# Two layer norms moved from ScalarE to VectorE operations with row scalars

## The chip, the cores and the metric

The kernel runs on one core of one Trainium2 chip. The metric is device microseconds of that core for one execution. A core has TensorE (matrix products), VectorE (DVE), ScalarE (ACT), GpSimd (POOL) and SyncE (SP); each works through its own queue in order, and they wait for each other through semaphores.

## The reference, cut to what matters

One block of a transformer on `x` of 2 x 2048 tokens of 128 features: a modulated layer norm, gated attention with a quadratic part inside groups of 64 tokens and a linear part over the sequence, a residual sum with a second norm behind the attention, and a mixture of 8 experts of which each token takes 2.

```python
def _layernorm(x, eps=1e-05):
    return (x - mean(x)) / sqrt(var(x) + eps)          # over the 128 features

h = _layernorm(x) * (1 + ca) + sa                       # norm 0
a = attention(ln(h, ln1_w, ln1_b), ...)                 # norm 1 (ln inside), heads, gate, Wo
x = x + ga * (ln(a @ Wo.T + bo) * ln2_w + ln2_b)        # norm 2: the "third" one
h = _layernorm(x) * (1 + cb) + sb                       # norm 3
x = x + gb * experts(h)                                 # routing, 8 experts, 2 per token
```

`ga` is a row of 128 per batch row, so `ga * ln2_w` and `ga * ln2_b` are too (`ln2w`, `ln2b` in the kernel).

## The kernel before, in words

Tokens are handled in 8 units of 512 (u = 0 to 7), a unit being T = 4 tiles of 128 tokens (partitions) by 128 features. Units 0 to 3 are the first batch row, 4 to 7 the second. Everything is float32. Up to about 235 us the kernel works through the units; behind that come the loop over 71 blocks of expert rows and a closing sum.

The first part is ordered by hand. The string `SCHEDULE` (lines 74 to 111) lists steps as `name.unit`; every engine walks the same list (`order()`, line 64) and takes the steps that are its own, in that order. So a step's place in the list is its place in its engine's queue, and a step that waits holds up what stands behind it on its engine.

A layer norm i (0 to 3) of unit u takes these steps:

- on VectorE `variance(i, src, u)` (line 559): four `bn_stats`, four `bn_aggr` into `mv` (mean and variance of each row), then two operations of 128x4: `minus` = -mean (line 568) and `var` = variance + eps (line 569). Step names: `stats_x` (i = 0), `stats_u` (1), inside `bias_y` (2), `stats_x2` (3).
- on GpSimd `inverse_root(i, u)` (line 362): `rstd` = var to the power -0.5, then `nmr` = minus * rstd. Step names: `root_x`, `root_u`, `root_y`, `root_x2`.
- on ScalarE `normalise` (line 428): four activations of 128x128 that compute rstd * x + nmr, with a scale and a bias of one number per row. Step names: `norm_x`, `norm_u`, `norm_y`, `norm_x2`.

Around norm 0: GpSimd's `modulate_x` (lines 385 to 392) multiplies and adds two rows of the modulation, `shift_x` (line 395) adds `ln2b` to x, and `stats_u` then takes the statistics of norm 1. `mod_gates.0` (line 523) is done once, on VectorE, and makes `ln2w` and `ln2b` from the modulation, whose second half ScalarE copies from PSUM (`copy_mod(1)`, line 449, behind norm_x.0).

Around norm 2: `bias_y` (line 620) adds bo to the attention's projection, giving `y`, and takes its statistics. `norm_y` writes `yn` from `y` on ScalarE. `weigh_y` (line 709) multiplies `yn` by `ln2w`, `add_y` (line 714) adds the result to x; each is one VectorE operation of 128x512. `stats_x2` and norm 3 follow, then `scale_h`, `shift_h`, TensorE's `turn_h` and `logits`, VectorE's `choose` and `rows` (which expert, which row), and GpSimd's `scatter_a` and `scatter_b` (line 371), 8 indirect DMAs a unit that send the rows to the experts' buffer. When all 64 have landed, the expert loop begins.

Of the other steps these are spoken of: `turn_z` and `project_qk`, `project_a`, `project_b` (TensorE; the last two use one bank of PSUM and wait for ScalarE's `gate_a` and `gate_b` to empty it), `silu_qk`, `silu_v` (ScalarE), `bias_a`, `bias_b` (VectorE, values out of PSUM), `rotate` (VectorE, three operations), `lin_kv` (TensorE) and `sum_lkv` (VectorE), `square` and `gated` (VectorE, before and behind `attend` on TensorE).

Of the kernel before, what the change touches and what calls it, by code (L numbers as in the profile page):

```python
# [74 lines left out]
stats_x.0 stats_x.1 root_x.0 root_x.1 norm_x.0 mod_gates.0 modulate_x.0 norm_x.1 modulate_x.1 stats_u.0  # L75
shift_x.0 stats_x.2 root_u.0 stats_u.1 shift_x.1 norm_u.0 stats_x.3 root_u.1 turn_z.0 root_x.2 z_columns.0
norm_u.1 project_qk.0 root_x.3 norm_x.2 turn_z.1 project_a.0 silu_qk.0 stats_x.4 modulate_x.2 bias_a.0 shift_x.2
gate_a.0 rotate.0 z_columns.1 project_b.0 root_x.4 norm_x.3 stats_u.2 turn_lin_k.0 gate_b.0 modulate_x.3
project_qk.1 lin_k.0 bias_b.0 quad_k.0 stats_x.5 silu_v.0 scores.0 silu_qk.1 root_u.2 stats_u.3 project_a.1
root_x.5 square.0 root_u.3 gate_a.1 norm_u.2 bias_a.1 project_b.1 shift_x.3 rotate.1 norm_u.3 lin_kv.0 turn_z.2  # L80
sum_lkv.0 bias_b.1 quad_k.1 turn_lin_k.1 gate_b.1 lin_k.1 z_columns.2 scores.1 silu_v.1 project_qk.2 square.1
norm_x.4 lin_kv.1 turn_z.3 silu_qk.2 sum_lkv.1 modulate_x.4 stats_x.6 project_a.2 bias_a.2 shift_x.4 gate_a.2
stats_u.4 z_columns.3 project_b.2 root_x.6 norm_x.5 rotate.2 root_u.4 project_qk.3 gate_b.2 modulate_x.5
norm_u.4 bias_b.2 turn_lin_k.2 stats_x.7 project_a.3 silu_qk.3 shift_x.5 stats_u.5 turn_z.4 root_x.7 bias_a.3
gate_a.3 rotate.3 root_u.5 silu_v.2 project_b.3 z_columns.4 lin_k.2 quad_k.2 turn_lin_k.3 bias_b.3 gate_b.3
lin_k.3 silu_v.3 lin_kv.2 sum_lkv.2 quad_k.3 lin_kv.3 sum_lkv.3 norm_u.5 attend.0 norm_x.6 modulate_x.6 norm_x.7
turn_z.5 gated.0 scores.2 z_columns.5 shift_x.6 project_out.0 stats_u.6 modulate_x.7 square.2 project_qk.4
bias_y.0 root_u.6 silu_qk.4 shift_x.7 stats_u.7 project_a.4 root_y.0 norm_u.6 rotate.4 attend.1 root_u.7
norm_y.0 bias_a.4 quad_k.4 weigh_y.0 gate_a.4 add_y.0 norm_u.7 turn_lin_k.4 gated.1 project_b.4 lin_k.4
stats_x2.0 scores.3 gate_b.4 bias_b.4 root_x2.0 project_out.1 square.3 silu_v.4 norm_x2.0 lin_kv.4 bias_y.1  # L90
attend.2 scale_h.0 root_y.1 sum_lkv.4 shift_h.0 norm_y.1 turn_z.6 gated.2 scores.4 z_columns.6 weigh_y.1
project_out.2 square.4 turn_h.0 add_y.1 project_qk.5 bias_y.2 h_columns.0 logits.0 silu_qk.5 choose.0 root_y.2
project_a.5 stats_x2.1 places.0 lean.0 project_qk.6 norm_y.2 rotate.5 root_x2.1 gate_a.5 silu_qk.6 project_b.5
rows.0 turn_lin_k.5 bias_a.5 scatter_a.0 turn_z.7 norm_x2.1 weigh_y.2 attend.3 bias_b.5 add_y.2 lin_k.5 quad_k.5
# [969 lines left out]
```

## Time and profile before

| what | us |
|---|---|
| median of 3 runs | 426.48 |
| lowest and highest | 425.29 and 426.60 |
| span of the profiled execution (its first to its last instruction) | 425.1 |
| median less that span | 1.4 |
| TensorE busy in the span | 297.7 (70%) |
| VectorE busy | 280.3 (66%) |
| GpSimd busy | 227.1 (53%) |
| ScalarE busy | 163.9 (39%) |

The profiled execution has no device time of its own beside its span; 425.1 is the value to which the runs' 425.29 to 426.60 compare. Busy times are sums over the whole span and mix stages with different limits. A row of a timeline gives start, duration, engine, line, operation, what it writes and reads, the shape and the count of operations merged; a bracket at its end gives the idle time before it and who ended it.

### The profile page before, as it was taken

How to read it: one execution, taken by the hardware profiler on the slowest of the kernel's cores; microseconds unless marked ns; L12 is line 12 of the kernel's file. 1: busy time of each engine (PE TensorE's matmuls, PEld its weight loads, DVE VectorE, ACT ScalarE, POOL GpSimd, SP SyncE). 2: the span in 40 equal slices, each digit the busy share in tenths (PEclk: the TensorE clock that was granted, in tenths of full speed). 3: DMA queues.
4: the chain of work that ended last, by engine and by line, in shares of the span. 5: the costliest groups of instructions: out<-in, count | busy, mean ns of one | idle time of the engine just before them, and what ended most of it. 6: DMA issues, size and time to landing. Idle time of an engine off the chain costs nothing.

```text
span 425.1 us, 8405 instructions
## 1 busy us (share of the span) xinstructions
PE 297.7 (70%) x2056; PEld 251.4 (59%) x2057; DVE 280.3 (66%) x1164; ACT 163.9 (39%) x309; POOL 227.1 (53%) x243
## 2 busy tenths in 40 slices
PE   3167887989997996822320599988989889899000
PEld 2034453778664696821320498988989889888000
DVE  1968684698987788886563156755755656566392
ACT  2368979384956223323200223333334233322000
POOL 4777383831372666777777034544445345445272
PEclk9759998999998999865555589999999999999655
...
GB/s 259 412 384 275 2 2 0 2 0 2 2 46 6 41 38 28 25 45 33 46 63 91 45 64 57 67 57 64 59 57 74 53 57 66 61 56 23 230 289 74
DMA packets 29544, 34.57 MB, mean 81 GB/s; under 512 B 4669, under 2 KB 23744, under 8 KB 29136
## 3 DMA queue, kind: packets, MB, share of 16 engines
q1 hardware_dynamic: 25200, 25.77, 18.9%
...
q8 instruction: 9, 0.15, 0.1%
...
## 4 chain that ended last, share of the span: by engine, by line
PE 45%; DVE 16%; issue 13%; POOL 12%; DVEq 4%; ACT 4%; DMA 3%; POOLq 1%; SPq 0%; ACTq 0%
PE bank L975 14%; PE bank L983 13%; POOL to_experts L376 8%; PE bank L895 3%; DVEq L803 3%; PE bank L872 2%; POOL rstd L365 2%; PE bank L877 2%; PE bank L915 2%; PE bank L968 2%; PE bank L917 2%; DVE stats L563 2%; DVE v L825 1%; PE bank L883 1%; DVE gate L825 1%
## 5 line engine op out<-in xcount | busy, mean ns | idle before, releaser
L412 POOL DMA_INDIRECT from_experts<-y,dest x71 | 69.3, 976 | 92.0 <-DVE y L796 90.8
L376 POOL DMA_INDIRECT to_experts<-hx,target x64 | 67.9, 1060 | 34.3 <-issue 19.4
L975 PE MATMUL bank<-zT,qa 128*128 128x128 f32 x568 | 79.2, 284 | 9.3 <-DVE zT L777 8.5
L975 PEld LDWEIGHTS bank<-zT,qa 128*128 128x128 f32 x568 | 71.5, 198 | 12.4 <-DVE zT L777 9.7
L983 PE MATMUL bank<-w_s,qb 128*128 x568 | 76.5, 278 | 0.4
L507 ACT ACTIVATE qb<-bank 128x512 f32<-128x512 f32 x71 | 42.4, 597 | 87.7 <-PE bank L975 87.4
L983 PEld LDWEIGHTS bank<-w_s,qb 128*128 128x128 f32 x568 | 69.8, 194 | 2.1 <-issue 2.0
L365 POOL TENSOR_TENSOR rstd<-var,half 128x4 f32<-128x4 f32 x32 | 34.8, 1087 | 32.3 <-DVE var L569 32.2
L774 DVE COPY qa<-w_s 128x512 f32 x71 | 30.0, 422 | 21.0 <-issue 19.0
L777 DVE COPY zT<-bank 128x128 f32<-128x128 f32 x71 | 20.6, 291 | 27.7 <-PE bank L968 27.7
L796 DVE TENSOR_SCALAR y<-bank,weight 128x128 f32<-128x128 f32 x71 | 24.9, 351 | 19.8 <-PE bank L983 19.5
L968 PE MATMUL bank<-con,go 128*128 128x128 f32 x71 | 19.8, 279 | 18.5 <-DMA go<-to_experts 18.5
L915 PE MATMUL bank<-headsT,lkv 128*128 128x128 f32 x128 | 25.0, 277 | 0.5 <-DVE lkv L701 0.5
L917 PE MATMUL bank<-att,v 128*128 128x128 f32 x128 | 24.7, 275 | 0.0
L872 PE MATMUL bank<-zT,wg_s 128*128 128x512 f32 x32 | 18.3, 656 | 7.7 <-ACT gate L464 5.0
L507 ACT ACT_TABLE_LOAD x8 | 10.3, 1283 | 33.7 <-PE bank L975 33.7
L968 PEld LDWEIGHTS bank<-con,go 128*128 128x128 f32 x71 | 10.4, 147 | 18.5 <-issue 18.5
L925 PE MATMUL bank<-wo_s,go 128*128 128x128 f32 x128 | 19.3, 314 | 2.1 <-DVE go L617 2.0
L431 ACT ACTIVATE hx<-X,nmr,rstd 128x128 f32<-128x128 f32 x32 | 13.2, 483 | 19.4 <-POOL nmr L368 19.4
L915 PEld LDWEIGHTS bank<-headsT,lkv 128*128 128x128 f32 x128 | 19.5, 192 | 1.5 <-DVE lkv L701 1.0
L925 PEld LDWEIGHTS bank<-wo_s,go 128*128 128x128 f32 x128 | 18.1, 225 | 3.4 <-DVE go L617 2.9
L932 PE MATMUL bank<-con,hx 128*128 128x128 f32 x32 | 6.5, 337 | 19.3 <-DVE hx L728 19.3
...
## 6 DMA issues: line engine op xcount, KB each, us to landing
...
```

The lines of the kernel that those rows point to most:

```text
L365: pool.tensor_tensor(rstd[:, i, u % 2, :], var[:, i, u % 2, :], half[:], ALU.pow)\
L376: pool.indirect_dma_start(out=to_experts, out_offset=bass.IndirectOffsetOnAxis(ap=target[:, u, t, k:k + 1], axis=0), in_=hx[:, T * u + t, ...
L412: pool.indirect_dma_start(out=from_experts, out_offset=bass.IndirectOffsetOnAxis(ap=dest[:, k:k + 1], axis=0), in_=yb[:, k, :], in_offset= ...
L507: act.activation(hid[:, k % 2, :], p_hid[k % 2][:, :], ACT.Gelu).then_inc(hid_ready, 1)
L774: dve.tensor_copy(w1_b[:, k % 2, :], w1_s[:, bass.ds(e, 1), :].rearrange("p e f -> p (e f)"))\
L872: pe.matmul(p_gate[:, :], wg_s[:, P * e:P * e + P], zT[:, u % 2, :], start=True, stop=True)\
L915: pe.matmul(tile, lkv[:, b, P * e:P * e + P], headsT[:, u % UB, P * t:P * t + P], start=True, stop=False)
L917: last = pe.matmul(tile, v[:, u % UB, t, P * e:P * e + P], att[:, u % 2, t, :], start=False, stop=True)
L925: last = pe.matmul(p_wo[:, P * t:P * t + P], go[:, u % 2, e, P * t:P * t + P], wo_s[:, e, :], start=(e == 0), stop=(e == EB - 1))
L968: pe.transpose(p_x[k % 2][:, 0:P], xb[:, k, 0:D], ident).then_inc(x_turned, 1)
L975: last = pe.matmul(p_hid[k % 2][:, P * f:P * f + P], w1_b[:, k % 2, P * f:P * f + P], xT[:, k % 2, :], start=True, stop=True)
L983: last = pe.matmul(p_y[k % 2][:, 0:D], hid[:, k % 2, P * f:P * f + P], w2_s[:, bass.ds(e, 1), f, :].rearrange("p e d -> p (e d)"), start=( ...
```

## The change

For norm 0, `norm_x` leaves ScalarE. VectorE does it with four operations of 128x128, one per tile, that subtract the mean and multiply by rstd, both taken as one number per row. `norm_x` keeps its place in the list, which is now its place in VectorE's queue. For norm 2, `norm_y` disappears from the list. `weigh_y` becomes four three-operand operations (y - mean) * ln2w, and `add_y` four of yn * rstd + x; `yn` is only single-buffered now. For both norms `minus` and `nmr` are no longer made. The second half of the modulation is copied by ScalarE at the head of `norm_u.0`, with nothing before it in the queue. The list is otherwise the same, step for step (385 entries, before 393).

```diff
--- before.py
+++ after.py
@@ inverse_root, GpSimd
                     .then_inc(rstd_ready[i], 1)
+                if i in (0, 2):
+                    return
                 pool.wait_ge(rstd_ready[i], u + 1)
@@ ScalarE
-                if step == "norm_x":
-                    after(act, z_ready, u - 1)
-                    normalise(0, xn[:, u % 2], tiles(u), u, xn_ready)
+                if step == "norm_u":
                     if u == 0:
                         copy_mod(1)
                         act.wait_ge(proj_in, 64)
-                elif step == "norm_u":
                     after(act, z_turned, u - 1)
                     normalise(1, z[:, u % 2], xn[:, u % 2], u, z_ready)
...
-                elif step == "norm_y":
-                    after(act, x2_ready, u - 1)
-                    normalise(2, yn[:, u % 2], y[:, u % 2], u, yn_ready)
@@ variance, VectorE
-                after(dve, (xn_ready, z_ready, yn_ready, h2n_ready)[i], u - 1)
+                after(dve, (xn_ready, z_ready, x2_ready, h2n_ready)[i], u - 1)
...
-                dve.tensor_scalar(minus[:, i, u % 2, :], mv[:, i, u % 2, :, 0], -1.0, None, ALU.mult)
+                if i in (1, 3):
+                    dve.tensor_scalar(minus[:, i, u % 2, :], mv[:, i, u % 2, :, 0], -1.0, None, ALU.mult)
@@ bias_out, VectorE
-                after(dve, yn_ready, u - 1)
+                after(dve, x2_ready, u - 1)
@@ VectorE
+                elif step == "norm_x":
+                    after(dve, z_ready, u - 1)
+                    dve.wait_ge(rstd_ready[0], u + 1)
+                    for t in range(T):
+                        last = dve.tensor_scalar(xn[:, u % 2, t, :], X[:, T * u + t, :], mv[:, 0, u % 2, t, 0:1],
+                                                 rstd[:, 0, u % 2, t:t + 1], ALU.subtract, ALU.mult)
+                    last.then_inc(xn_ready, 1)
...
                 elif step == "weigh_y":
-                    dve.wait_ge(yn_ready, u + 1)
                     dve.wait_ge(gates_known, 1)
-                    dve.tensor_tensor(yn[:, u % 2], yn[:, u % 2], ln2w[:, u // UB:u // UB + 1, :].to_broadcast([P, T, D]),
-                                      ALU.mult).then_inc(yw_ready, 1)
+                    after(dve, x2_ready, u)
+                    for t in range(T):
+                        last = dve.scalar_tensor_tensor(out=yn[:, t, :], in0=y[:, u % 2, t, :], scalar=mv[:, 2, u % 2, t, 0:1],
+                                                        in1=ln2w[:, u // UB, :], op0=ALU.subtract, op1=ALU.mult)
+                    last.then_inc(yw_ready, 1)
                 elif step == "add_y":
                     dve.wait_ge(yw_ready, u + 1)
                     dve.wait_ge(x_shifted, u + 1)
-                    dve.tensor_tensor(tiles(u), tiles(u), yn[:, u % 2], ALU.add).then_inc(x2_ready, 1)
+                    dve.wait_ge(rstd_ready[2], u + 1)
+                    for t in range(T):
+                        last = dve.scalar_tensor_tensor(out=X[:, T * u + t, :], in0=yn[:, t, :], scalar=rstd[:, 2, u % 2, t:t + 1],
+                                                        in1=X[:, T * u + t, :], op0=ALU.mult, op1=ALU.add)
+                    last.then_inc(x2_ready, 1)
```

The start of the list, which the prediction follows closest:

```
stats_x.0 stats_x.1 root_x.0 root_x.1 norm_x.0 mod_gates.0 modulate_x.0 norm_x.1 modulate_x.1 stats_u.0 shift_x.0
stats_x.2 root_u.0 stats_u.1 shift_x.1 norm_u.0 stats_x.3 root_u.1 turn_z.0 root_x.2 z_columns.0 norm_u.1
```

## Rows read from the trace of the kernel before

**Rows 1.** The stage table: stretch, length, busy PE, PEld, DVE, ACT, POOL, clock, DMA

```profile
79.00:102.00 23.00, 21.67 (x149) 17.50 (x148) 20.66 (x76) 14.54 (x31) 10.35 (x13) 1.00 0.00 1
...
102.00:116.00 14.00, 13.66 (x80) 9.67 (x80) 13.33 (x63) 10.22 (x21) 3.04 (x5) 1.00 0.00 1
...
172.00:235.00 63.00, 19.53 (x120) 16.98 (x118) 39.65 (x206) 12.31 (x32) 47.52 (x50) 0.58 0.16 52
```

**Rows 2.** The chain of waits: start, us, what

```profile
21.39 1.02 POOL rstd L365
...
37.26 1.15 issue
...
160.00 1.66 ACT yn L431 x4
```

**Rows 3.** Groups of instructions by form: busy us, mean ns of one

```profile
L717 DVE TENSOR_TENSOR X<-X,yn 128x512 f32<-128x512 f32 x8 | 5.5, 686 | 0.1
...
L563 DVE BATCH_NORM_STATS2 stats<-X 128x6 f32<-128x128 f32 x64 | 13.8, 278 | 4.0 <-ACT xn L431 3.9
...
L787 DVE SCALAR_TENSOR_TENSOR weight<-is_first,go 128x1 f32<-128x1 f32 x71 | 15.6, 219 | 2.5
```

**Rows 4.** VectorE's timeline at the start

```profile
12.57 0.29 DVE L520 TENSOR_SCALAR mod<-mod 128x256 f32<-128x256 f32 x1 [0.39 <-ACT mod L439]
...
13.90 1.37 DVE L533 TENSOR_SCALAR go<-go 128x512 f32<-128x512 f32 x1
...
15.30 2.77 DVE L536 SCALAR_TENSOR_TENSOR mod<-go 128x256 f32<-128x256 f32 x2
...
18.10 1.37 DVE L541 TENSOR_TENSOR ln2w<-mod,row 128x256 f32<-128x256 f32 x1
...
19.73 0.86 DVE L563 BATCH_NORM_STATS2 stats<-xn 128x6 f32<-128x128 f32 x4
```

**Rows 5.** GpSimd's timeline

```profile
19.95 1.27 POOL L398 TENSOR_TENSOR X<-X,ln2b 128x512 f32<-128x512 f32 x1 [0.76 <-DVE ln2b L541]
...
37.20 1.26 POOL L391 TENSOR_TENSOR xn<-xn,mod 128x512 f32<-128x512 f32 x1
...
74.48 1.26 POOL L388 TENSOR_TENSOR xn<-xn,mod 128x512 f32<-128x512 f32 x1 [6.99 <-ACT xn L431]
...
79.61 1.27 POOL L391 TENSOR_TENSOR xn<-xn,mod 128x512 f32<-128x512 f32 x1
```

**Rows 6.** VectorE's timeline behind the start

```profile
37.22 1.27 DVE L568 TENSOR_SCALAR minus<-mv 128x4 f32<-128x4 f32 x1
...
68.46 0.69 DVE L575 TENSOR_TENSOR v<-bank,row 128x512 f32<-128x512 f32 x1 [1.40 <-PE bank L877]
...
78.65 1.29 DVE L617 TENSOR_TENSOR go<-bank,gate 128x512 f32<-128x512 f32 x2 [3.93 <-PE bank L917]
...
81.16 0.17 DVE L568 TENSOR_SCALAR minus<-mv 128x4 f32<-128x4 f32 x1
...
161.69 0.69 DVE L712 TENSOR_TENSOR yn<-yn,ln2w 128x512 f32<-128x512 f32 x1 [0.61 <-ACT yn L431]
```

**Rows 7.** GpSimd's timeline in its scatters

```profile
176.35 1.50 POOL L376 DMA_INDIRECT to_experts<-hx,target  x1 [0.30 <-issue]
...
177.87 1.05 POOL L365 TENSOR_TENSOR rstd<-var,half 128x4 f32<-128x4 f32 x1
...
179.00 0.20 POOL L368 TENSOR_TENSOR nmr<-minus,rstd 128x4 f32<-128x4 f32 x1
```

**Rows 8.** The timelines of ScalarE and TensorE around 91 us

```profile
90.22 0.69 ACT L464 ACTIVATE gate<-bank,col 128x512 f32<-128x512 f32 x1
...
91.01 1.10 PE L872 MATMUL bank<-zT,wg_s 128*128 128x512 f32 x2 [1.12 <-issue]
...
94.29 1.06 ACT L468 ACTIVATE v<-v 128x1024 f32<-128x1024 f32 x1 [1.11 <-DVE v L575]
...
95.66 1.91 PE L895 MATMUL bank<-v,lin_k 128*32 128x256 f32 x8
```

More of the change, by code:

```diff
@@ L74 @@
 SCHEDULE = """
[L75 to L94, printed above, removed]
@@ L110 @@
[L110 removed]
+stats_x.0 stats_x.1 root_x.0 root_x.1 norm_x.0 mod_gates.0 modulate_x.0 norm_x.1 modulate_x.1 stats_u.0 shift_x.0
+stats_x.2 root_u.0 stats_u.1 shift_x.1 norm_u.0 stats_x.3 root_u.1 turn_z.0 root_x.2 z_columns.0 norm_u.1
+project_qk.0 root_x.3 norm_x.2 turn_z.1 project_a.0 silu_qk.0 stats_x.4 modulate_x.2 bias_a.0 shift_x.2 gate_a.0
+rotate.0 z_columns.1 project_b.0 root_x.4 norm_x.3 stats_u.2 turn_lin_k.0 gate_b.0 modulate_x.3 project_qk.1 lin_k.0
@@ new lines @@
+bias_b.0 quad_k.0 stats_x.5 silu_v.0 scores.0 silu_qk.1 root_u.2 stats_u.3 project_a.1 root_x.5 square.0 root_u.3
+gate_a.1 norm_u.2 bias_a.1 project_b.1 shift_x.3 rotate.1 norm_u.3 lin_kv.0 turn_z.2 sum_lkv.0 bias_b.1 quad_k.1
+turn_lin_k.1 gate_b.1 lin_k.1 z_columns.2 scores.1 silu_v.1 project_qk.2 square.1 norm_x.4 lin_kv.1 turn_z.3
+silu_qk.2 sum_lkv.1 modulate_x.4 stats_x.6 project_a.2 bias_a.2 shift_x.4 gate_a.2 stats_u.4 z_columns.3 project_b.2
+root_x.6 norm_x.5 rotate.2 root_u.4 project_qk.3 gate_b.2 modulate_x.5 norm_u.4 bias_b.2 turn_lin_k.2 stats_x.7
@@ new lines @@
+project_a.3 silu_qk.3 shift_x.5 stats_u.5 turn_z.4 root_x.7 bias_a.3 gate_a.3 rotate.3 root_u.5 silu_v.2 project_b.3
+z_columns.4 lin_k.2 quad_k.2 turn_lin_k.3 bias_b.3 gate_b.3 lin_k.3 silu_v.3 lin_kv.2 sum_lkv.2 quad_k.3 lin_kv.3
+sum_lkv.3 norm_u.5 attend.0 norm_x.6 modulate_x.6 norm_x.7 turn_z.5 gated.0 scores.2 z_columns.5 shift_x.6
+project_out.0 stats_u.6 modulate_x.7 square.2 project_qk.4 bias_y.0 root_u.6 silu_qk.4 shift_x.7 stats_u.7
+project_a.4 root_y.0 norm_u.6 rotate.4 attend.1 root_u.7 bias_a.4 quad_k.4 weigh_y.0 gate_a.4 add_y.0 norm_u.7
@@ new lines @@
+turn_lin_k.4 gated.1 project_b.4 lin_k.4 stats_x2.0 scores.3 gate_b.4 bias_b.4 root_x2.0 project_out.1 square.3
+silu_v.4 norm_x2.0 lin_kv.4 bias_y.1 attend.2 scale_h.0 root_y.1 sum_lkv.4 shift_h.0 turn_z.6 gated.2 scores.4
+z_columns.6 weigh_y.1 project_out.2 square.4 turn_h.0 add_y.1 project_qk.5 bias_y.2 h_columns.0 logits.0 silu_qk.5
+choose.0 root_y.2 project_a.5 stats_x2.1 places.0 lean.0 project_qk.6 rotate.5 root_x2.1 gate_a.5 silu_qk.6
+project_b.5 rows.0 turn_lin_k.5 bias_a.5 scatter_a.0 turn_z.7 norm_x2.1 weigh_y.2 attend.3 bias_b.5 add_y.2 lin_k.5
@@ new lines @@
+quad_k.5 scale_h.1 gate_b.5 rotate.6 silu_v.5 z_columns.7 scatter_b.0 lin_kv.5 project_a.6 gated.3 quad_k.6
+stats_x2.2 project_qk.7 gate_a.6 bias_a.6 root_x2.2 shift_h.1 project_out.3 silu_qk.7 sum_lkv.5 turn_lin_k.6
+bias_y.3 turn_h.1 lin_k.6 norm_x2.2 scores.5 rotate.7 root_y.3 project_b.6 h_columns.1 logits.1 scale_h.2 choose.1
+gate_b.6 quad_k.7 project_a.7 bias_b.6 lean.1 square.5 silu_v.6 places.1 gate_a.7 rows.1 lin_kv.6 project_b.7
+bias_a.7 scatter_a.1 sum_lkv.6 gate_b.7 bias_b.7 turn_lin_k.7 shift_h.2 lin_k.7 silu_v.7 weigh_y.3 turn_h.2 add_y.3
```

30 lines of the change are left out of this document (12 added, 18 removed).

## Prediction

> **What bounds the kernel now.** I read the stage table first [rows 1]. Behind 235 us, in the expert loop and the closing sum, nothing is touched: those 190 us stay. In front of that, TensorE (21.67 of 23 us) and VectorE (20.66) are both nearly full from 79 to 102 us, VectorE (13.33 of 14) from 102 to 116, and from 172 to 235 GpSimd is the busiest (47.52 of 63), with its scatters. ScalarE, which the change relieves, is nowhere the fullest.
>
> Second, the chain of waits [rows 2] says who sets the pace inside a stage: at the start GpSimd's rstd of unit 0's second norm, at 37.26 a stall of 1.15 us on VectorE, and so on over TensorE and VectorE to the scatters. Of the 16 normalisations that leave ScalarE it holds two: unit 0's xn at the very start and unit 4's yn at 160.00. So the relief is worth those two places and a few waits behind ScalarE's order, while what VectorE gains in work lies on the path wherever VectorE is full.
>
> Third, prices [rows 3, 4, 6] and the places where VectorE meets GpSimd [rows 4 to 6].
>
> **Prices.** A two-tensor operation of 128x512 takes 0.686 us, a 128-wide statistics operation 0.278 [rows 3]: 1.06 ns an element, 0.135 us for 128. A three-operand operation with a row scalar takes 0.219 at 128x1 [rows 3], so the new one at 128 wide takes 0.354. Four statistics operations of 0.278 take 0.86 together [rows 4]: each starts some 0.09 before the one in front ends. So a new one occupies 0.265 and four 1.06, where the single 128x512 occupied 0.60: each of weigh_y and add_y costs VectorE +0.46. Bounds: 0.13 each, the 128x1 row (four 0.52, a gain of 0.08), and 0.354, no overlap (+0.82). I take the middle, the only one with the right width.
>
> The two-scalar, one-tensor operation of norm_x is not in the trace. A one-tensor operation takes 0.17 at 4 elements [rows 6] and 0.29 at 256 [rows 4], 0.5 ns an element: 0.219 + 0.067 = 0.285, occupying 0.20, four 0.80. Bounds: 0.13 each (0.52) and 0.265, the other slope (1.06). ScalarE spent 1.66 on such a step [rows 2]. A dropped `minus` frees VectorE for 0.08. A dropped nmr frees GpSimd for 0.28: rstd ends at 178.92, nmr at 179.20 [rows 7].
>
> The Trainium skill (VectorE: DVE Perf Modes, the section on the TRN2 errata) gives SBUF operations a fixed cost per instruction, 58 cycles plus one per element, which speaks against splitting a 512-wide operation in four. By it four take 0.78 us, +0.18 a step instead of my +0.46, an estimate; the rows carry a larger fixed part.
>
> **The start, units 0 and 1.** norm_x.0 now stands on VectorE in front of mod_gates, which began at 12.57 after 0.39 of idle time [rows 4]. Less one `minus` and the overlap, norm_x.0 starts at 12.02 and ends its share at 12.82: mod_gates starts 0.25 late. From 13.90 on four of its operations alternated with four GpSimd multiplications and took 1.37 to 1.39 [rows 4] instead of 0.41 (256 wide, by the slope): 3.9 us of stall. norm_x.1 is now behind mod_gates, so GpSimd has only modulate_x.0, two multiplications, to run beside it: half the stall, -1.95. mod_gates ends at 19.73 + 0.25 - 1.95 = 18.03, norm_x.1 at 18.9, and modulate_x.1, twice 1.3 us, runs to 21.6. Queued behind it on GpSimd stand shift_x.0 (before at 19.95 [rows 5]) and root_u.0 (before at 21.39 [rows 2], now 23.0), and norm_u.0, turn_z.0 and all projections wait for that: **+1.6**, on the chain. That ScalarE copies the second modulation 1.5 us earlier gives nothing, since VectorE is busy until 12.
>
> norm_x.2 falls where VectorE waited for ScalarE's xn: nothing lost. norm_x.3 stands between rotate.0 and stats_u.2, on the chain: **+0.8**. Behind it `minus` at 37.22 took 1.27 [rows 6], as it met the second multiplication of modulate_x.3 [rows 5]. Now norm_x.3 itself releases modulate_x.3, and 1.3 us of statistics bring the small operations to just where its first multiplication gives way to the second. Stalled again or not is open, 0 or -1.2; I take **-0.6**. norm_x.4, .6 and .7 lie in waits of VectorE for TensorE (3.93 us at 78.65 [rows 6]) and cost nothing. norm_x.5 pushes rotate.2 and .3 by 0.8 in a full stretch, but the wait of 1.40 at 68.46 [rows 6] takes it up; without that cover it would cost 0.8.
>
> norm_x.6 must wait for sum_lkv.3 on VectorE, done at 74.72, so modulate_x.6 starts at 75.6, before 74.48, and the second multiplication of modulate_x.7 at 80.7, before 79.61 [rows 5]. Then it covers 81.16, where the small operations of stats_u.6 stand on the chain [rows 6]: 0 or +0.8, I take **+0.4**.
>
> **79 to 116 us.** norm_y.0 no longer stands before gate_a.4 on ScalarE. project_b.4 (91.01, TensorE idle for 1.12) starts just as that gate ends (90.22 + 0.69) [rows 8], so it goes 0.9 earlier. But lin_kv.4 (95.66) also needs silu_v.4, which ends at 95.35 and waits for VectorE [rows 8]. VectorE there carries weigh_y.0 and add_y.0, +0.92, less a wait of 0.22 and one `minus`: +0.6. So the 0.9 is taken back, and past the cover of 0.3 it is **+0.3**. From 102 to 115 VectorE has no idle time: weigh_y.1 and add_y.1 less one `minus`, **+0.8**. That moves the first scatter.
>
> **116 to 172 us.** Eight scatters, then a ScalarE norm. norm_y.3's absence frees a gate before project_a.7, but 0.4 us at most get past silu_v.6, and the chain runs through root_x2.3 behind the scatters: nothing. From 153 to 172 VectorE is full but for 0.61 us of wait for yn [rows 6]. That goes; weigh_y.4 and add_y.4 bring +0.92; two `minus` go, -0.16: **+0.15**. The new wait of add_y for rstd is hidden, rstd being done some 5 us before.
>
> **172 to 235 us.** GpSimd paces itself. nmr of y.6 and y.7 go: **-0.56**. VectorE's +0.92 a unit is covered: rows.4 was done 1.7 us and rows.5 2.4 us before their scatters.
>
> **Sum.** 1.6 + 0.8 - 0.6 + 0.4 + 0.3 + 0.8 + 0.15 - 0.56 = +2.9. The profiled span of 425.1 becomes 428.0; the median of the runs, 426.5, lies 1.4 above that span, and becomes **429.4 us**.
>
> **The rivals.** *Waits win* (faster): a row scalar operation occupies 0.13 us. Then the start costs 1.1, norm_x.3 0.52, the stall of 1.2 goes, 79 to 116 us give -0.46 and -0.24, 153 to 172 -0.93, GpSimd -0.56: -1.8, **424.7 us**. It decides from an occupancy of about 0.18 downwards. For it: the 128x1 row. Against it: no 128-wide row of two passes comes near. Chance 0.17.
>
> *ScalarE's order pays* (no change): prices as forecast, but the 0.9 of gate_a.4 comes through (1.2 better than my +0.3), the stall at 37.22 goes in full (0.6) and none comes at 81 (0.4): +0.7, **427.2 us**. For it: TensorE's idle 1.12 ends with a ScalarE gate [rows 8]. Against it: the 0.3 of cover. Chance 0.22.
>
> *Full slope and contention* (slower still): norm_x 1.06, a y step +0.72, both stalls hit: 1.6 + 0.5 + 1.06 + 0.8 + 0.84 + 1.36 + 0.67 - 0.56 = +6.3, and a scatter more stretched by add_y, 1.50 at 176.35, some 0.5 longer than its neighbours [rows 7], +0.5: **433.3 us**. Against it: VectorE's cover in the last stage. Chance 0.15.
>
> The Trainium skill (SBUF — State Buffer, Who interferes with whom) has VectorE's second port pair as an exclusive lock shared with GpSimd, taken by one-tensor operations in their two-port mode and, against GpSimd reads, by two-tensor ones. By that rule norm_x blocks and is blocked, as in the last rival. The trace agrees on the stalls of `minus`.
>
> That the change does not shorten a norm's own chain is not likely, as 1.66 of ScalarE and 0.28 of GpSimd leave it; the question is who waited.
>
> **How the numbers follow.** Forecast 0.46, rivals 0.17, 0.22, 0.15. A measurement of this kernel tells 0.3%, 1.3 us, from no change. Faster: nearly all of the first rival, 0.16. Within: the second and the forecast's lower edge, 0.25. Slower: 0.59. The range, 424.7 to 432.8, leaves out the far half of the first and of the last rival.
>
> **What would show it.** Right: the first rstd of root_u at 23.0 instead of 21.39, the first scatter 3 us later, VectorE never idle for yn, 0.28 us less between a y rstd and the next scatter, the expert loop as before. Wrong: four new operations in other than 1.06 or 0.80 us, the start no later, or a later stage that gives the delay back.

## The result and the profile after

The changed kernel takes 429.1 us (median of 8 runs, 427.9 to 430.9) where before takes 425.6 us beside it (8 runs): ratio 1.0084, 95% interval 1.0063 to 1.0106. It is slower by 3.5 us; 429.4 us, +2.9, was forecast. That the two absolute times lie within 0.3 us is in part luck: the forecast was built on the median of 3 runs of before, 426.5, which is 0.9 above that of the 8. The profiled execution has a span of 428.2 us against 425.1. From here on a difference in us against before is (ratio - 1) x 425.6.

The engines' line of the changed kernel's page: busy us, share of the span, instructions.

```profile
PE 297.1 (69%) x2056; PEld 250.3 (58%) x2057; DVE 296.1 (69%) x1228; ACT 139.8 (33%) x245; POOL 224.3 (52%) x227
```

ScalarE lost 24 us of work, VectorE got 16. The stage table of the changed kernel, columns as in [rows 1]:

```profile
79.00:102.00 23.00, 20.23 (x135) 15.96 (x134) 22.37 (x73) 11.16 (x22) 12.72 (x13) 1.00 0.00 1
102.00:116.00 14.00, 13.13 (x90) 10.54 (x91) 12.23 (x54) 4.82 (x8) 2.38 (x2) 1.00 0.00 1
172.00:235.00 63.00, 22.21 (x138) 19.52 (x134) 46.43 (x248) 9.69 (x24) 46.27 (x48) 0.58 0.15 48
```

The cuts are those of before while the work has moved some 5 us later, so a line mixes in a bit of the stage ahead. It still shows that from 79 to 102 us VectorE (22.37 of 23) is now the fuller one, ahead of TensorE (20.23), where before it was the other way round [rows 1].

Prices, the groups by form of the changed kernel (busy us, mean ns of one):

```profile
L682 DVE TENSOR_SCALAR xn<-X,mv,rstd 128x128 f32<-128x128 f32 x32 | 11.8, 435 | 1.1 <-POOL rstd L363 1.0
...
L715 DVE SCALAR_TENSOR_TENSOR yn<-y,mv,ln2w 128x128 f32<-128x128 f32 x32 | 9.2, 348 | 0.1
...
L723 DVE SCALAR_TENSOR_TENSOR X<-yn,rstd,X 128x128 f32<-128x128 f32 x32 | 9.1, 348 | 0.1
```

The y part costs what was forecast: 0.348 us each (0.354), four in 1.13 (forecast 1.06 occupied, and an end 0.09 later). norm_x (L682) does not: the mean of 0.435 holds stalls, and undisturbed four take 1.11 us and not 0.80 plus the overlap. The Trainium skill (VectorE: DVE Perf Modes, its section on the TRN2 errata) makes four of the y operations 0.78 us, an estimate from its fixed cost per instruction; the same section of the Trainium skill says that this cost is too low for a single operation. The measured 1.13 disagrees with the 0.78, and the measurement decides.

The start. VectorE's timeline in the changed kernel, against [rows 4]:

```profile
12.28 1.11 DVE L682 TENSOR_SCALAR xn<-X,mv,rstd 128x128 f32<-128x128 f32 x4
13.31 0.29 DVE L514 TENSOR_SCALAR mod<-mod 128x256 f32<-128x256 f32 x1
...
14.63 1.37 DVE L527 TENSOR_SCALAR go<-go 128x512 f32<-128x512 f32 x1
16.04 1.70 DVE L530 SCALAR_TENSOR_TENSOR mod<-go 128x256 f32<-128x256 f32 x2
...
18.45 1.11 DVE L682 TENSOR_SCALAR xn<-X,mv,rstd 128x128 f32<-128x128 f32 x4
```

And GpSimd's, against [rows 5]:

```profile
13.47 2.25 POOL L388 TENSOR_TENSOR xn<-xn,mod 128x512 f32<-128x512 f32 x1
...
19.64 1.26 POOL L388 TENSOR_TENSOR xn<-xn,mod 128x512 f32<-128x512 f32 x1 [2.52 <-DVE xn L682]
...
23.42 1.02 POOL L363 TENSOR_TENSOR rstd<-var,half 128x4 f32<-128x4 f32 x1
```

The gates (`mod_gates.0`) run from 13.31 to 18.45, 5.14 us where before they took 7.16 (12.57 to 19.73 [rows 4]): 2.02 us of their stalls went, 1.95 forecast. But norm_x.1 stands behind them, GpSimd waits 2.52 us for it, and the rstd on the chain [rows 2] starts at 23.42 instead of 21.39.

Further on, VectorE behind the start, against [rows 6]:

```profile
36.86 1.11 DVE L682 TENSOR_SCALAR xn<-X,mv,rstd 128x128 f32<-128x128 f32 x4
...
39.20 0.17 DVE L563 TENSOR_SCALAR minus<-mv 128x4 f32<-128x4 f32 x1
...
77.08 0.42 DVE L703 SCALAR_TENSOR_TENSOR lkv<-bank,lkv 32x256 f32<-32x256 f32 x1 [2.27 <-PE bank L903]
77.53 5.16 DVE L682 TENSOR_SCALAR xn<-X,mv,rstd 128x128 f32<-128x128 f32 x8
82.72 1.29 DVE L612 TENSOR_TENSOR go<-bank,gate 128x512 f32<-128x512 f32 x2
...
85.23 0.17 DVE L563 TENSOR_SCALAR minus<-mv 128x4 f32<-128x4 f32 x1
```

and what GpSimd does beside the row of 5.16 us:

```profile
78.73 1.30 POOL L388 TENSOR_TENSOR xn<-xn,mod 128x512 f32<-128x512 f32 x1 [8.06 <-DVE xn L682]
80.11 1.27 POOL L391 TENSOR_TENSOR xn<-xn,mod 128x512 f32<-128x512 f32 x1
```

The `minus` that took 1.27 at 37.22 [rows 6] takes 0.17 at 39.20; none of these small operations stalls at 85. Instead norm_x.6 and norm_x.7, eight operations of together some 2.1 us, take 5.16: norm_x.6 releases modulate_x.6, and norm_x.7 stands beside that work. VectorE's row merges the two norms; GpSimd's first multiplication waits for norm_x.6 and starts at 78.73, so norm_x.6 took no more than 1.2 us and the other 4.0 are norm_x.7's. The gated.0 behind them (L612) starts with no idle time, where before VectorE had waited 3.93 us for it [rows 6].

### The profile page after: what moved, and what is told of

Read it like the earlier page. It is cut to its first block, busy times and chain, and to the rows that moved or that the text cites. A ratio compares the mean times of both kernels' runs of the same rounds, so it can differ in the third digit from the quotient of the medians.

```text
span 428.2 us, 8382 instructions
## 1 busy us (share of the span) xinstructions
PE 297.1 (69%) x2056; PEld 250.3 (58%) x2057; DVE 296.1 (69%) x1228; ACT 139.8 (33%) x245; POOL 224.3 (52%) x227
## 4 chain that ended last, share of the span: by engine, by line
PE 32%; DVE 14%; issue 4%; DVEq 4%; POOL 2%; DMA 2%; ACT 1%; POOLq 0%; SPq 0%
PE bank L983 14%; PE bank L991 13%; DVEq L811 3%; PE bank L976 2%; POOL to_experts L376 2%; PE bank L946 2%; DVE v L833 1%; DVE gate L833 1%; DVE stats L557 1%; DVE yn L715 1%; PE bank L940 1%; PE bank L933 1%; DMA v<-from_experts 1%; DVE top_i L633 1%; DVE X L723 1%
## 5 line engine op out<-in xcount | busy, mean ns | idle before, releaser
L412 POOL DMA_INDIRECT from_experts<-y,dest x71 | 69.1, 974 | 91.3 <-DVE y L804 89.5
L983 PE MATMUL bank<-zT,qa 128*128 128x128 f32 x568 | 78.6, 282 | 9.1 <-DVE zT L785 8.0
L376 POOL DMA_INDIRECT to_experts<-hx,target x64 | 66.7, 1043 | 32.8 <-issue 17.6
L983 PEld LDWEIGHTS bank<-zT,qa 128*128 128x128 f32 x568 | 70.9, 196 | 12.1 <-DVE zT L785 9.3
L782 DVE COPY qa<-w_s 128x512 f32 x71 | 29.8, 420 | 20.9 <-issue 18.9
L388 POOL TENSOR_TENSOR xn<-xn,mod 128x512 f32<-128x512 f32 x8 | 11.1, 1393 | 24.8 <-DVE xn L682 24.8
L933 PE MATMUL bank<-wo_s,go 128*128 128x128 f32 x128 | 17.9, 298 | 3.4 <-DVE go L612 3.3
L431 ACT ACTIVATE hx<-X,nmr,rstd 128x128 f32<-128x128 f32 x32 | 13.2, 482 | 21.4 <-POOL nmr L368 21.4
```

Source lines behind the costliest of these rows:

```text
L376: pool.indirect_dma_start(out=to_experts, out_offset=bass.IndirectOffsetOnAxis(ap=target[:, u, t, k:k + 1], axis=0), in_=hx[:, T * u + t, ...
L412: pool.indirect_dma_start(out=from_experts, out_offset=bass.IndirectOffsetOnAxis(ap=dest[:, k:k + 1], axis=0), in_=yb[:, k, :], in_offset= ...
L782: dve.tensor_copy(w1_b[:, k % 2, :], w1_s[:, bass.ds(e, 1), :].rearrange("p e f -> p (e f)"))\
L933: last = pe.matmul(p_wo[:, P * t:P * t + P], go[:, u % 2, e, P * t:P * t + P], wo_s[:, e, :], start=(e == 0), stop=(e == EB - 1))
L983: last = pe.matmul(p_hid[k % 2][:, P * f:P * f + P], w1_b[:, k % 2, P * f:P * f + P], xT[:, k % 2, :], start=True, stop=True)
```

## Where the time went

Starts read from the timelines of the two kernels, us; the last column is the growth of the difference from line to line.

| point | before | after | difference | growth |
|---|---|---|---|---|
| bias_b.0 on VectorE | 38.48 | 39.35 | +0.87 | +0.87 |
| sum_lkv.0 | 47.37 | 49.89 | +2.52 | +1.65 |
| sum_lkv.3 | 74.30 | 77.08 | +2.78 | +0.26 |
| gated.0 | 78.65 | 82.72 | +4.07 | +1.29 |
| gated.2 | 101.38 | 105.70 | +4.32 | +0.25 |
| first scatter | 115.98 | 121.11 | +5.13 | +0.81 |
| first scatter of unit 3 | 172.42 | 177.32 | +4.90 | -0.23 |
| end of the last scatter | 233.46 | 237.93 | +4.47 | -0.43 |
| end of the span | 425.1 | 428.2 | +3.1 | -1.4 |

Three things in this table have to be told apart from the change's own work. The first is where an execution begins: unit 0's first rstd, ahead of all that the change moves, starts at another time in each execution (GpSimd in before, in the changed kernel and in the run nmr_kept, whose code is the changed kernel's up to 89 us and which is described below):

```profile
8.29 1.04 POOL L365 TENSOR_TENSOR rstd<-var,half 128x4 f32<-128x4 f32 x1 [3.46 <-DVE var L569]
```

```profile
8.49 1.04 POOL L363 TENSOR_TENSOR rstd<-var,half 128x4 f32<-128x4 f32 x1 [3.66 <-DVE var L564]
```

```profile
7.24 1.04 POOL L363 TENSOR_TENSOR rstd<-var,half 128x4 f32<-128x4 f32 x1 [2.41 <-DVE var L564]
```

So 0.20 of the first line's +0.87 is no growth by the change. Times of two kernels are compared best when they are counted from this rstd.

The second is how the early growth is spread. Between bias_b.0 and sum_lkv.0 TensorE's granted clock fell to its lower level. In the changed kernel's windows (columns as [rows 1]):

```profile
42.00:44.00 2.00, 0.28 (x2) 0.00 (x0) 1.88 (x11) 2.00 (x4) 1.89 (x2) 1.00 0.00 0
44.00:46.00 2.00, 1.60 (x4) 1.06 (x5) 1.96 (x4) 2.00 (x6) 1.61 (x2) 0.86 0.00 0
46.00:48.00 2.00, 2.00 (x6) 0.76 (x5) 1.52 (x3) 1.74 (x5) 0.00 (x0) 0.50 0.00 0
```

and in those of nmr_kept:

```profile
42.00:44.00 2.00, 0.13 (x1) 0.00 (x0) 1.88 (x11) 2.00 (x4) 1.90 (x3) 1.00 0.00 1
44.00:46.00 2.00, 1.46 (x5) 0.96 (x6) 1.96 (x4) 2.00 (x6) 1.74 (x3) 1.00 0.00 0
46.00:48.00 2.00, 2.00 (x11) 0.89 (x9) 1.67 (x3) 1.74 (x5) 0.00 (x0) 1.00 0.00 0
```

Both were nearly idle on TensorE from 42 to 44 us; in one the clock then went from 2.4 to 1.2 GHz (1.00 to 0.50) and eight matmuls of lin_kv.0 took 2.77 us, in the other it stayed and they took 1.91. But the changed kernel had gained before what it lost there: its clock had risen earlier (mean granted clock from 30 to 34 us 0.78, in nmr_kept 0.58). Counted from unit 0's first rstd, the four kernels with this code (the changed one, x_only, x_norm_y3_late and nmr_kept) stand level at sum_lkv.3, at 68.6 to 68.7 us, and at gated.0, at 74.2 to 74.4, with the fall of the clock or without it. Before stands there at 66.0 and 70.4. So the +1.65 is not to be taken off the change: it costs 3.9 us up to gated.0 in these two traces, 2.6 of them up to sum_lkv.3 and 1.3 behind it. Against the trace of y_only, whose code up to there is that of before and which stands at 64.7 and 69.1, it is 5.2: one trace of each kernel gives this to within a microsecond or so, no better.

The third is the expert loop. Behind the last scatter the ten other kernels that were profiled took 190.2 to 191.5 us to the end of the span and before took 191.6, with nothing changed there. Some 0.6 of the 1.4 given back is again the clock: the third group of eight L975 matmuls (L983 in the changed kernel) began 12.0 us behind the end of the last scatter in both, but took 1.81 us in before (at 245.48) and 1.19 in the changed kernel (at 249.97), as the clock rose early in it and not at its end; the groups behind it take 1.06 in both. What the rest of the 1.4 is stays open.

In these traces the change so costs 3.9 us up to gated.0 and, by the four lines behind it, +0.25 + 0.81 - 0.23 - 0.43 = +0.4 from there to the end of the scatters: 4.3, of which the loop gave back 1.4. The runs say 3.5.

## The experiments

Of the last two kernels there is one time each, 427.2 and 430.9 us, and they are here for their traces.

| kernel | ratio to before, interval | us against before | root_u.0 | sum_lkv.3 | gated.0 | first scatter | scatters' end |
|---|---|---|---|---|---|---|---|
| before | 1 | 0 | 21.4 | 74.3 | 78.7 | 116.0 | 233.5 |
| the change | 1.0084 [1.0063, 1.0106] | +3.6 | 23.4 | 77.1 | 82.7 | 121.1 | 237.9 |
| x_only | 1.0127 [1.0107, 1.0147] | +5.4 | 23.1 | 76.9 | 82.6 | 119.9 | 238.7 |
| y_only | 0.9998 [0.9970, 1.0027] | -0.1 | 21.0 | 72.3 | 76.7 | 115.1 | 231.6 |
| x67 | 1.0068 [1.0048, 1.0087] | +2.9 | 22.4 | 77.1 | 81.5 | 119.9 | 237.4 |
| gates_late | 1.0026 [1.0002, 1.0050] | +1.1 | 18.3 | 74.1 | 79.7 | 118.1 | 234.5 |
| before_gates_late | 0.9985 [0.9966, 1.0004] | -0.6 | 17.9 | 72.9 | 77.2 | 114.5 | 232.8 |
| y_gates_late | 0.9974 [0.9958, 0.9991] | -1.1 | 18.9 | 72.8 | 77.2 | 115.6 | 232.8 |
| both_moves | 1.0001 [0.9982, 1.0020] | 0.0 | 18.3 | 74.7 | 79.1 | 117.5 | 233.7 |
| x_norm_y3_late | 1.0102 [1.0078, 1.0126] | +4.3 | 22.3 | 76.1 | 81.7 | 119.0 | 236.8 |
| immediates | | | 22.2 | 75.5 | 79.8 | 118.8 | 235.1 |
| nmr_kept | | | 22.2 | 75.9 | 81.6 | 120.0 | 237.7 |

The five columns on the right are starts (the last an end) in one profiled execution each. Unit 0's first rstd started at 8.3 in before, 8.5 in the changed kernel, 8.2 in x_only, 7.6 in y_only, 8.4 in y_gates_late and at 7.2 to 7.5 in the others, and a difference between two rows of a column holds that too.

**The two parts apart.** x_only is the changed kernel with norm_y, weigh_y and add_y as before; y_only is it with norm_x on ScalarE and its nmr again.

The change to the changed kernel for x_only:

```diff
-                if i in (0, 2):
+                if i == 0:
...
+                elif step == "norm_y":
+                    after(act, x2_ready, u - 1)
+                    normalise(2, yn[:, u % 2], y[:, u % 2], u, yn_ready)
```

and for y_only:

```diff
-                elif step == "norm_x":
-                    after(dve, z_ready, u - 1)
...
+                if step == "norm_x":
+                    after(act, z_ready, u - 1)
+                    normalise(0, xn[:, u % 2], tiles(u), u, xn_ready)
```

> Half of the change: norm 0 on VectorE as in the changed kernel, norm 2 as before. Theory (the row scalar norm of the first layer norm is the cost, by its place in the queue and by what it meets on GpSimd): the changed kernel's trace is 4.1 us late at gated.0 of unit 0, where no step of norm 2 has run yet, and gains of some 0.6 come after, so this half alone costs +2.6 us, 428.2. Rival (the eight longer y steps in VectorE's full stages are the cost): at most +1 us, 426.6.

> The other half: norm 2 as in the changed kernel, norm 0 on ScalarE as before. Theory: +0.25 from 79 to 102 us, +0.83 from 102 to 116, +0.24 from 153 to 172 and -0.43 in GpSimd's last stage, the distances read between the two traces: +0.9 us, 426.5. Rival: +2.5 us or more, 428.

The x part alone costs 5.4 us, more than the whole and twice what was expected; the y part alone changes nothing that can be told (-0.1), where +0.9 was expected. So the loss is the first norm's, which the prediction had at +2.2, and the y part, which it had at +0.7, is worth -1.8 once the first norm is on VectorE. The y_only trace shows its balance: from gated.0 to the first scatter 38.4 us (before 37.3, so +1.1, the two terms forecast there), then 55.9 to the first scatter of unit 3 (56.4) and 60.7 to the scatters' end (61.0). Its lead of 2 us at gated.0 is no part of that: its code there is that of before, and 0.7 of the lead stood already at unit 0's first rstd.

**norm_x.6 and .7 away from modulate_x.6.** In x67 they stand in VectorE's waits for lin_kv.2 and .3.

```diff
-lin_k.3 silu_v.3 lin_kv.2 sum_lkv.2 quad_k.3 lin_kv.3
-sum_lkv.3 norm_u.5 attend.0 norm_x.6 modulate_x.6 norm_x.7
+lin_k.3 silu_v.3 lin_kv.2 norm_x.6 sum_lkv.2 quad_k.3 lin_kv.3
+norm_x.7 sum_lkv.3 norm_u.5 attend.0 modulate_x.6
```

> The changed kernel with norm_x.6 moved before sum_lkv.2 and norm_x.7 before sum_lkv.3 in the list, into two waits of VectorE for TensorE of 2.4 and 2.3 us. Theory: in the changed kernel norm_x.7 met modulate_x.6 on GpSimd and the eight operations took 5.16 us instead of 2.1, which made gated.0 1.3 us late; that goes, -1.3 us, 427.8. Rival (gated.0 is late because attend.0 is): no change, 429.1.

```profile
75.01 2.08 DVE L683 TENSOR_SCALAR xn<-X,mv,rstd 128x128 f32<-128x128 f32 x4 [0.86 <-ACT z L432]
77.12 0.42 DVE L704 SCALAR_TENSOR_TENSOR lkv<-bank,lkv 32x256 f32<-32x256 f32 x1
81.47 1.29 DVE L613 TENSOR_TENSOR go<-bank,gate 128x512 f32<-128x512 f32 x2 [3.93 <-PE bank L926]
```

VectorE's timeline in x67: gated.0 waits for TensorE again, 3.93 us as in before, and comes 4.4 us behind sum_lkv.3 (before 4.4, the changed kernel 5.6). So the +1.29 of the table is norm_x.7's stall. The kernel's time moved by 0.7 us, less than the 1.3 expected, and the rows above show why: at its new place norm_x.7 meets GpSimd's work for unit 6 as well, its four operations take 2.08 us instead of 1.11, and sum_lkv.3 behind them starts 3.39 us after sum_lkv.2 instead of 2.69. The move took away 1.3 and brought 0.7. The intervals of the two kernels overlap: shown in the trace, not beyond doubt in the runs.

**The gates later.** gates_late is the changed kernel with mod_gates.0 and the two shifts that need it behind root_x.2, out of norm_x.1's way.

```diff
-stats_x.0 stats_x.1 root_x.0 root_x.1 norm_x.0 mod_gates.0 modulate_x.0 norm_x.1 modulate_x.1 stats_u.0 shift_x.0
-stats_x.2 root_u.0 stats_u.1 shift_x.1 norm_u.0 stats_x.3 root_u.1 turn_z.0 root_x.2 z_columns.0 norm_u.1
+stats_x.0 stats_x.1 root_x.0 root_x.1 norm_x.0 modulate_x.0 norm_x.1 modulate_x.1 stats_u.0 stats_x.2 root_u.0
+stats_u.1 norm_u.0 root_u.1 root_x.2 turn_z.0 mod_gates.0 stats_x.3 z_columns.0 norm_u.1 root_x.3 shift_x.0
+shift_x.1
```

> The changed kernel with mod_gates.0, shift_x.0 and shift_x.1 moved behind stats_u.1 and root_x.2, so that norm_x.1 and modulate_x.1 no longer wait for them. Theory (the queue behind mod_gates makes the start late, and a late start goes through to the end): root_u.0 at about 19.3 us instead of 23.4, of which 2 to 4 us reach the end: 425 to 427. Rival (a later stage has cover, as the loads or TensorE's clock set the pace): 428.5 to 429.5.

before_gates_late and y_gates_late are before and y_only with the same move (in before's list the norm_y steps stay where they are).

> The kernel before, with the gates' nine operations (mod_gates.0) and the two shifts that need them moved behind root_x.2 and stats_x.3. In before they stall beside modulate_x and hold the second norm's statistics of unit 0 from about 16.4 to 19.73 us; with the move its root should start near 18.2 us instead of 21.39, as it does (18.25) in the changed kernel with the same move. Theory A (about 2 us of the change's cost are norm_x.0 and norm_x.1 standing in line with the gates on VectorE at the start; with the gates away the change costs only what is left, some 1.8 us): before with the move 424.9 us, ratio to before 0.999, so 1.8 us under the changed kernel with the move (426.7). Theory B (the start is not where the change costs; the gates' move pays the same 2.4 us in both kernels): 423.0 us, ratio 0.994, 3.7 us under it.

> The y part of the change alone (first norm on ScalarE) with the gates' move of the run above. Theory A (the y part is neutral, and VectorE's first norm is the whole cost): the same as before with the move within 0.7 us, near 425 us. Theory B (the y part pays once the start is quick, because ScalarE then has slack and VectorE is relieved behind): 1 us or more under before with the move. At 423.5 us or less it beats both kernels.

GpSimd in gates_late, and below it in before_gates_late, the rstd of unit 0's second norm:

```profile
18.25 1.02 POOL L364 TENSOR_TENSOR rstd<-var,half 128x4 f32<-128x4 f32 x1
```

```profile
17.92 1.02 POOL L365 TENSOR_TENSOR rstd<-var,half 128x4 f32<-128x4 f32 x1 [0.17 <-DVE var L569]
```

gates_late takes 426.7 us, in the range that its theory gave (425 to 427). With the move the x and y parts together start 0.3 us later than before does and no longer 2.0, and the change costs 1.1 + 0.6 = 1.7 us instead of 3.6. Theory A of before_gates_late had 1.8. So some 1.9 us of the change's cost is norm_x.0 and .1 in one line with the gates; with the three intervals together that is 1.9 give or take 1.6. y_gates_late is 0.5 us under before_gates_late by the ratios, as theory A said, and 0.8 by the medians, and so the y part is near neutral here too. It is the one version whose whole interval lies below before, by 0.3% (424.8 us): little, but it beats both kernels, and it leaves norm_x on ScalarE.

Where this 0.3% sits shows in the granted clock that each run has as a mean over its span. Nine of y_gates_late's twelve runs had 0.865 or 0.866 and took 423.6 to 425.3 us, three had 0.859 and took 425.9 to 426.3. All 29 runs of before beside it had 0.855 to 0.862, with a median of 425.8. At before's clock this version shows no gain. y_only splits in the same way: five runs at 0.866 to 0.869 with 422.2 to 424.4 us, seven at 0.858 or 0.859 with 425.4 to 427.9; and all of x_only's lie low, at 0.849 to 0.855. So a part of these differences seems to go through TensorE's clock; whether the clock is their cause, and for how much, no run tests.

**Both moves.** both_moves has the lines of gates_late, and those of x67.

```diff
-sum_lkv.3 norm_u.5 attend.0 norm_x.6 modulate_x.6 norm_x.7
+norm_x.7 sum_lkv.3 norm_u.5 attend.0 modulate_x.6
```

> The changed kernel with both moves: the gates and their shifts later, and norm_x.6 and norm_x.7 ahead of sum_lkv.2 and sum_lkv.3, so that neither stands beside modulate_x.6. Theory A (the two places are costs of their own and add): 426.7 less 0.8 = 425.9 us, so within 0.3% of the kernel before. Theory B (they overlap: what is won at the start is waited away at the same TensorE steps before 80 us): no better than 426.7 us.

It takes as long as before (1.0001), 0.7 us under gates_late by the medians and 1.1 by the ratios where 0.8 was expected: the two places add, as far as two intervals that overlap can say. With both taken out the change costs nothing that can be told against before, and about 0.6 us against before_gates_late.

**The price of a row scalar.** Here norm_x takes constants: both in the even units, the subtracted one in the odd ones. The mean of the first norm, and in the even units its scale, are so left out of the result; only the time is of interest.

```diff
-                        last = dve.tensor_scalar(xn[:, u % 2, t, :], X[:, T * u + t, :], mv[:, 0, u % 2, t, 0:1],
-                                                 rstd[:, 0, u % 2, t:t + 1], ALU.subtract, ALU.mult)
+                        last = dve.tensor_scalar(xn[:, u % 2, t, :], X[:, T * u + t, :], 0.0,
+                                                 1.0 if u % 2 == 0 else rstd[:, 0, u % 2, t:t + 1],
+                                                 ALU.subtract, ALU.mult)
```

> The changed kernel with norm_x taking constants in place of row scalars: both scalars constants in the even units, the subtracted one a constant and rstd's row scalar in the odd ones, so the first norm's mean, and in the even units its scale, are left out of what is computed. It measures the price. Theory A (a row scalar keeps the operation at one element per cycle): even units as L587 and L612's kind, 128x128 in about 0.21 us and four in 0.8 or less; odd units as the changed kernel's, four in 1.11 us. Theory B (the 0.1 us more than forecast is a fixed cost of an instruction that fetches a scalar per row, and the rate is two elements per cycle): four in 0.8 in the even units and about 0.95 in the odd ones. If the even units also take 1.1, the price has nothing to do with the scalars.

VectorE's timeline of immediates, units 2, 3, 6 and 7:

```profile
27.28 0.63 DVE L682 TENSOR_SCALAR xn<-X 128x128 f32<-128x128 f32 x4 [1.04 <-POOL rstd L363]
...
36.51 0.87 DVE L682 TENSOR_SCALAR xn<-X,rstd 128x128 f32<-128x128 f32 x4
...
75.91 0.63 DVE L682 TENSOR_SCALAR xn<-X 128x128 f32<-128x128 f32 x4
76.46 2.91 DVE L682 TENSOR_SCALAR xn<-X,rstd 128x128 f32<-128x128 f32 x4
```

Its groups by form, of the windows 27 to 28 and 36 to 38 us:

```profile
L682 DVE TENSOR_SCALAR xn<-X 128x128 f32<-128x128 f32 x4 | 0.6, 220 | 1.0 <-POOL rstd L363 1.0
...
L682 DVE TENSOR_SCALAR xn<-X,rstd 128x128 f32<-128x128 f32 x4 | 0.9, 279 | 0.0
```

And the changed kernel's, of the window 28 to 31 us:

```profile
L682 DVE TENSOR_SCALAR xn<-X,mv,rstd 128x128 f32<-128x128 f32 x4 | 1.1, 339 | 1.0 <-POOL rstd L363 1.0
```

0.220, 0.279 and 0.339 us with none, one and two row scalars; four in 0.63, 0.87 and 1.11. Each row scalar adds 0.06 us to this operation at 128x128; whether that is a fixed cost or one that grows with the width was not measured. Theory B was right in kind (it had 0.95 for one scalar, 0.87 came), theory A, the full slope with a row scalar, is out, since it had 1.11 for one: the 0.220 lies on the line of the other one-tensor operations, 0.17 at 4 elements and 0.29 at 256 [rows 4, 6]. And unit 7's four still take 2.91 us beside GpSimd's multiplications. The Trainium skill (SBUF — State Buffer, Who interferes with whom) says of one-tensor operations in their two-port mode that they and GpSimd block each other; with the rate shown here, the trace agrees.

**The product kept.** The changed kernel with GpSimd's nmr product behind the root of y computed again, its result unused.

```diff
-                if i in (0, 2):
+                if i == 0:
                     return
...
-                pool.tensor_tensor(nmr[:, i, u % 2, :], minus[:, i, u % 2, :], rstd[:, i, u % 2, :], ALU.mult)\
+                pool.tensor_tensor(nmr[:, i, u % 2, :], (minus if i != 2 else rstd)[:, i, u % 2, :], rstd[:, i, u % 2, :], ALU.mult)\
```

> The changed kernel with GpSimd's product behind the root of y kept (one 128x4 product in each unit, its result read by nobody). The prediction took 0.56 us off GpSimd's last stage for two such products. From the first scatter of unit 3 to the end of the last scatter the kernels with this product took 61.04 (before), 61.2 (x part alone) and 61.7 us (before with the gates' move), those without it 60.0 to 60.7 (six kernels). Theory A (the products make the difference): 61.0 to 61.7 us here. Theory B (VectorE's or ScalarE's side of the y part makes it): 60.0 to 60.7.

GpSimd in nmr_kept, and below it in the changed kernel, the same place:

```profile
181.34 1.15 POOL L363 TENSOR_TENSOR rstd<-var,half 128x4 f32<-128x4 f32 x1
182.56 0.20 POOL L368 TENSOR_TENSOR nmr<-rstd 128x4 f32<-128x4 f32 x1
183.30 1.03 POOL L376 DMA_INDIRECT to_experts<-hx,target  x1 [0.54 <-issue]
```

```profile
182.74 1.09 POOL L363 TENSOR_TENSOR rstd<-var,half 128x4 f32<-128x4 f32 x1
184.03 1.03 POOL L376 DMA_INDIRECT to_experts<-hx,target  x1 [0.20 <-issue]
...
191.53 1.03 POOL L376 DMA_INDIRECT to_experts<-hx,target  x1 [0.90 <-DVE hx L665]
```

From rstd's start to the next scatter 1.96 us with the product, 1.29 without: it costs 0.67 here, of which the idle time in front of the scatter is 0.34. The whole stage, from the first scatter of unit 3 (176.42) to the end of the last (237.65), takes 61.2 us, in the range of theory A, against 60.6 in the changed kernel. With one execution a kernel that stands on the split over all of them: 61.0 to 62.1 us in the five with the product, 60.0 to 60.7 in the seven without.

**Why the x part alone costs more than both.** x_norm_y3_late is x_only with one step later on ScalarE.

```diff
-rotate.7 root_y.3 project_b.6 h_columns.1 norm_y.3 logits.1 scale_h.2
-choose.1 gate_b.6 quad_k.7
+rotate.7 root_y.3 project_b.6 h_columns.1 logits.1 scale_h.2
+choose.1 gate_b.6 norm_y.3 quad_k.7
```

> The x part alone, with ScalarE's norm_y.3 (1.63 us) moved behind gate_b.6 in the list. The x part alone came out at 430.8 us, 1.7 us over the whole change. In its trace norm_y.3 runs 135.36 to 136.99 ahead of the gate that frees project_b.6's bank, TensorE waits 1.10 us there, its granted clock falls, and lin_kv.6 takes 2.97 us. Theory A (this place is the difference: the whole change has no norm_y on ScalarE, and so not this wait): the wait at project_b.6 shrinks to 0.4 us or less and the time comes to 429.0 to 429.7 us. Theory B (the difference is spread over all eight norm_y, or is elsewhere): within 0.5 us of 430.8.

TensorE in x_only, project_b.6 and lin_kv.6:

```profile
137.66 2.05 PE L879 MATMUL bank<-zT,wg_s 128*128 128x512 f32 x2 [1.10 <-issue]
...
141.55 2.97 PE L902 MATMUL bank<-v,lin_k 128*32 128x256 f32 x8
```

The same in x_norm_y3_late:

```profile
135.56 1.83 PE L879 MATMUL bank<-zT,wg_s 128*128 128x512 f32 x2
...
139.73 1.91 PE L902 MATMUL bank<-v,lin_k 128*32 128x256 f32 x8 [0.42 <-ACT v L467]
```

The wait of 1.10 is gone, and so is the low clock under lin_kv.6. That wait did not make the clock fall, though: it fell here too (0.50 from 136 to 138 us), but was back at 1.00 by 140, where in x_only it stayed at 0.50 until 142. From the first scatter to that of unit 3 the kernel takes 55.7 us instead of 57.6. But its scatters then took 62.1 us instead of 61.2, and the time came to 429.9, 0.9 under x_only and 0.2 above what theory A allowed: both theories missed, A by less. So norm_y.3's place is about one half of the 1.8 us between x_only and the whole change by the medians; the two intervals overlap, and the trace alone shows the mechanism. That the product of above is the rest is argued from its 0.67 us a unit; it was not tried on x_only.

## Why the prediction was right, point by point

The total, +2.9, came out at +3.5, in direction and size, but not by its terms. Up to gated.0 they gave +1.8 (1.6 + 0.8 - 0.6) and the traces 3.9; behind it the trace shows +0.4 up to the end of the scatters where +1.1 was forecast (0.4 + 0.3 + 0.8 + 0.15 - 0.56); and the runs came out 0.8 below the sum of the traces. The split in parts was no better: +2.2 for the x part and +0.7 for the y part, measured alone +5.4 and -0.1. So the closeness of the total is in part luck.

The 1.4 us between span and median, which the forecast adds at its end, is no fixed step either. In the executions that have both numbers the time is 1.8 to 2.1 us longer than the span (430.02 and 428.2 in the changed kernel), so the profiled execution of before took about 427, an estimate from these, and was one of its slower ones.

- **Prices of the y part**: right (0.348 for 0.354).
- **Price of norm_x**: the term was mis-sized. 0.285 took one row scalar in, with the 128x1 row that has one [rows 3], and left the second out; measured 0.339, four in 1.11, so 1.03 us of VectorE for a step and not 0.80.
- **The start, +1.6**: right in mechanism and near in size. Counted from unit 0's first rstd, that of root_u.0 starts at 14.93 or 14.94 us in all five executions with the new start, and at 13.10 in before and 13.38 in y_only: +1.6 to +1.8. That moving the gates takes some 1.9 us of the cost away shows that it reached the end. In the changed kernel's trace 1.1 of it seems to come back at once: bias_a.0 stood at 33.38 before and 34.33 now, and the likely reason is that TensorE's clock rose at about the same moment in both (mean granted clock from 30 to 34 us 0.75 before, 0.78 now), so that the later work found it high: project_a.0 took 1.57 us before and 1.02 now. In x_only, nmr_kept and x_norm_y3_late, with the same code, it did not come back there (27.2 to 27.3 us from the first rstd to bias_a.0, 25.8 in the changed kernel, 25.1 in before), and at sum_lkv.3 all four are level. Of the 2.6 us that are lost there, the start gives 1.8 and norm_x.3 with its stall -0.1; the other 0.8 stays open, and is less than the 1.3 by which before and y_only differ there with the same code.
- **norm_x.3, +0.8, with the stall at 37.22, -0.6**: 1.03 and -1.10. The stall went in full; the middle of two ends was the wrong choice, and the sum by chance near.
- **norm_x.4, .6 and .7 cost nothing; the stall at 81.16, +0.4**: the step that failed. The wait of 3.93 [rows 6] was cover for two steps at their undisturbed price. I let norm_x.6 release modulate_x.6 and did not ask what stood beside that on VectorE, which was norm_x.7: 5.16 us instead of 2.1, and gated.0, which the prediction had on time, 1.29 us late. The stall that I did expect there, of `minus`, did not come.
- **79 to 102, +0.3, and 102 to 116, +0.8**: +0.25 and +0.81. The mechanism of the first stands in the rows below, against [rows 8]: project_b.4's wait of 1.12 us shrank to 0.27, and TensorE waits 1.00 us for silu_v.4 instead, which waits for VectorE.

ScalarE and TensorE in the changed kernel:

```profile
98.87 1.06 ACT L465 ACTIVATE v<-v 128x1024 f32<-128x1024 f32 x1 [2.47 <-DVE v L570]
```

```profile
94.23 1.10 PE L880 MATMUL bank<-zT,wg_s 128*128 128x512 f32 x2 [0.27 <-issue]
...
99.98 0.40 PE L903 MATMUL bank<-v,lin_k 128*32 128x256 f32 x1 [1.00 <-ACT v L465]
```

- **116 to 172, +0.15**: -0.23, within what executions differ by.
- **GpSimd's last stage, -0.56**: -0.43, and nmr_kept shows that it is the product. But the size is right by two errors: the product costs 0.67 us at the place above and not 0.28, since 0.34 of idle time in front of the next scatter goes with it, and VectorE's cover there is thinner than I had it: the scatter of unit 4 at 191.53 waits 0.90 us for `rows`, and the chain of waits now holds the y steps (the changed kernel):

```profile
201.00 1.17 DVE yn L715 x4
204.02 1.05 DVE X L723 x4
```

- **The expert loop as before**: 1.4 us shorter in this execution, as in several other kernels (y_gates_late 190.4 us from the scatters' end on, before_gates_late 190.9), with the clock's rise for 0.6 of it.
- **The rivals**: *Waits win* fell with its price, 0.26 occupied by a y operation against its limit of 0.18. *ScalarE's order pays* had the two stalls right and the gate wrong, as the rows above show. *Full slope and contention* had norm_x at 1.06, near 1.03 for a wrong reason, and contention, at another place than it said.
